# A MetaFormer pair of blocks on one core: the experts' weights spread in halves, and a variance computed on GpSimd

## The chip, the cores and the metric

The kernel runs on one core of a Trainium2 chip. The metric is device time in microseconds of one execution; lower is better. The engines are named as in the profile: PE (TensorE; PEld are its weight loads), DVE (VectorE), ACT (ScalarE), POOL (GpSimd) and SP (SyncE, which issues DMAs).

## The reference

The input x has 256 x 256 positions (tokens) with 64 channels. Two blocks follow each other, each a triangular "conv" and a token mixer, with residuals. Only the last mixer, a mixture of experts, is touched by the change:

```python
x = x + _L0_conv_ref(_ln_c(x), ...)
t = t + _L0_ffn_ref(_ln_t(t), ...)          # a recurrent scan
x = x + _L1_conv_ref(_ln_c(x), ...)
t = t + _L1_ffn_ref(_ln_t(t), router_w, router_b, expert_w, expert_b)

def _L1_ffn_ref(x, router_w, router_b, expert_w, expert_b):
    B, N, D, C, E, K = (8, 4096, 64, 64, 8, 2)
    router_probs = jax.nn.softmax(x @ router_w + router_b, axis=-1)
    top_p, top_i = jax.lax.top_k(router_probs, K)
    top_p = top_p / jnp.sum(top_p, axis=-1, keepdims=True)
    expert_out = jnp.einsum('bnd,edc->bnec', x, expert_w) + expert_b
    gathered = jnp.take_along_axis(expert_out, top_i[..., None], axis=2)
    return jnp.einsum('bnk,bnkc->bnc', top_p, gathered)
```

`_ln_t` is a layer norm over the 64 channels: the mean is taken off and the result is divided by sqrt(variance + 1e-5). Each token then goes through its two best of eight experts, weighted by a softmax over those two.

## The kernel before

The program runs the stages one after the other: the first conv, the input of the scan, the scan and the second conv, and `experts` (from line 1383), the last 500 us or so, which alone is changed.

**Units and steps.** The experts work in 64 units of four rows (R = 4), 1,024 tokens each. Every engine runs the same sequence of steps s by its own function `step(s)`, and in a step it serves several units at different stages: DVE measures unit s + 11, POOL finds the scales of unit s + 10, ACT normalises unit s + 9, PE turns (`flip`) and rates unit s + 8, PE and DVE spread and scale unit s, PE applies the experts to unit s - 1, POOL finishes unit s - 2. Some work is done once for four units; which step of the four does it is told by the turn, s mod 4. The order on an engine is the order written in its `step`, and the engines meet by semaphores alone. The first 16 and the last 16 steps are written out, and those between run in a loop of eight steps.

**The layer norm.** DVE takes `bn_stats` of a unit (`measure`, in two parts, L1522) and, behind the second part, one small `tensor_scalar` that turns the sums into variance plus 1e-5 (`var`, 128 x 8, L1526). POOL raises it to the power -0.5 (`rstd`, L1638) and makes the shift (`lift`, L1641 and L1643) in `find_scales`. ACT applies both; for the first eight units (SHARED) DVE does half of that.

**The router.** PE's `rate` (L1833) makes the logits, ACT copies them, and once in four units DVE (`choose`, parts 0 to 3, in turns 0 and 1) and POOL (`weigh`, parts 0 to 3, in turns 0 to 2) find the two best experts and their shares, in small dependent steps that pass between the two engines. PE turns the shares (`turn_shares`, L1843, at the head of turn 3's step), ACT and DVE copy them as 16-bit halves into `wt16`.

**The experts.** `spread_out(u, g)` (L1860) multiplies rows of `wt16` with a matrix of ones and zeros, so that each token's weight for each expert stands in all 64 channels. It does so for four quarters of a unit at a time, named by FOURS[g] as pairs (h, i): i is the row of the unit and, at the same time, the strip of 32 rows of the array that the matmul uses (`select[32 * i:32 * i + 32, ...]`). Four PSUM banks, pb[0] to pb[3], take one quarter each; that is 4 x 4 = 16 matmuls of 32 x 128 weights and 128 columns. DVE's `scale_inputs` (L1578) multiplies two banks at once with the doubled inputs `xd` into `xe`, so that it reads the banks in two pairs, k = 0 and 1. A unit therefore has two spreads (g = 0, 1) and four ex_xe. Before a spread PE waits until both pairs of the last one are read:

```python
FOURS = [[(0, 0), (0, 2), (1, 1), (1, 3)], [(1, 0), (1, 2), (0, 1), (0, 3)]]
if g or (u - 1).real:
    pe.wait_ge(xe_made, u.n * PAIRS + g * 2)
```

`add_experts` (L1876) multiplies `xe` with the experts' matrices and adds over the experts, in two halves of four matmuls each; ACT copies the sum to `yt`, `turn_outputs` (L1888) turns it back to tokens, ACT copies it (`take_turned`, L1785), POOL adds the residual (`finish`, L1691), and ACT issues the store.

PE's step is written in this order; the number of records in the profile is twice the number of matmuls where the data are 32-bit:

```python
if s.mod(4) == 3:
    turn_shares(s + 1)
add_experts(s - 1, 0); flip(s + 8); spread_out(s, 1); add_experts(s - 1, 1)
for u in rated(s):
    rate(u)
spread_out(s + 1, 0); turn_outputs(s - 1)
```

Of the kernel before, what the change touches and what calls it, by code (L numbers as in the profile page):

```python
# [18 lines left out]
ALU = mybir.AluOpType  # L19
# [5 lines left out]
C = 64  # L25
H = 2
R = 4
# [1356 lines left out]
def experts(nc, tag, x, packed, selector, out, ident, numbers):  # L1384
    T = H * R
    EP = E // 2
    F16 = mybir.dt.float16
    HALF = P // 2
    with Scope(nc, tag) as m:
# [3 lines left out]
        for name, width in EXPERT_PACK:  # L1393
# [14 lines left out]
        stats = [m.sb(f"stats{q}", [P, T, 3]) for q in range(4)]  # L1408
        var = [m.sb(f"var{q}", [P, T]) for q in range(4)]
# [27 lines left out]
        counted, var_made, scaled, multiplied, known, xn_made, xt_made, zt_made, l_made, l_copied = (  # L1437
            m.sem(n) for n in ("counted", "var_made", "scaled", "multiplied", "known", "xn_made", "xt_made", "zt_made", "l_made", "l_copied"))
        ranked, weighed, share_made, w_made, w_turned, w_copied, w_split = (
            m.sem(n) for n in ("ranked", "weighed", "share_made", "w_made", "w_turned", "w_copied", "w_split"))  # L1440
        spread_made = [m.sem(f"spread_made{q}") for q in range(2)]
        xe_made = m.sem("xe_made")
        xn_dve = m.sem("xn_dve")
        SHARED = 8
        RAMP = -3
        e_made, y_copied, y_turned, turned_copied, out_made, seen = (
            m.sem(n) for n in ("e_made", "y_copied", "y_turned", "turned_copied", "out_made", "seen"))
        RANK_STEPS, WEIGH_STEPS = 8, 6
        PAIRS = R * H // 2
        FOURS = [[(0, 0), (0, 2), (1, 1), (1, 3)], [(1, 0), (1, 2), (0, 1), (0, 3)]]  # L1450
# [8 lines left out]
        def row_block(u):  # L1459
            return bass.ds(u.n * R, R)  # L1460

        def rated(s):

            if s.looped or s.n > RAMP + 1:
                return [s + 8]
            return [s + 7] if s.n <= RAMP else [s + 7, s + 8]

        with nc.Block() as block:
# [43 lines left out]
            def _(dve):  # L1512
                def measure(u, part):
                    if not u.real:
                        return
                    q = u.mod(4)
                    if part == 0:
                        if (u - 4).real:
                            dve.wait_ge(multiplied, u.n - 3)
                        dve.wait_ge(x_in[u.mod(8)], u.div(8) * 16 + 16)  # L1520
                    for i in (2 * part, 2 * part + 1):
                        dve.bn_stats(stats[q][:, i * H:(i + 1) * H, :].rearrange("p t s -> p (t s)"),  # L1522
                                     xs[u.mod(8)][:, :, i, :].rearrange("p h c -> p c h")).then_inc(counted, 1)
                    if part == 1:
                        dve.wait_ge(counted, (u.n + 1) * R)
                        dve.tensor_scalar(var[q][:], stats[q][:, :, 2], 1.0 / C, 1e-5, ALU.mult, ALU.add  # L1526
                                          ).then_inc(var_made, 1)
# [99 lines left out]
            def _(pool):  # L1627
                def find_scales(u):

                    if not u.real:  # L1630
                        return
                    q = u.mod(4)
                    pool.wait_ge(var_made, u.n + 1)
                    if (u - 4).real:
                        pool.wait_ge(xn_made, u.n - 3)
                        if not u.looped and u.n - 4 < SHARED:
                            pool.wait_ge(xn_dve, u.n - 3)
                    pool.tensor_tensor(rstd[q][:], var[q][:], numbers[:, 0:1].to_broadcast([P, T]), ALU.pow  # L1638
                                       ).then_inc(scaled, 1)
                    pool.wait_ge(scaled, u.n + 1)  # L1640
                    pool.tensor_tensor(lift[q][:], stats[q][:, :, 1], rstd[q][:], ALU.mult).then_inc(multiplied, 1)  # L1641
                    pool.wait_ge(multiplied, u.n + 1)
                    pool.tensor_tensor(lift[q][:], numbers[:, 1:2].to_broadcast([P, T]), lift[q][:], ALU.subtract  # L1643
                                       ).then_inc(known, 1)
# [163 lines left out]
            def _(pe):  # L1808
                def flip(u):
                    if not u.real:  # L1810
                        return
                    pe.wait_ge(xn_made, u.n + 1)
                    if not u.looped and u.n < SHARED:
                        pe.wait_ge(xn_dve, u.n + 1)
                    if (u - 1).real:
                        pe.wait_ge(zt_made, u.n)
                    for i in range(R):
                        ins = pe.transpose(tp[:, i * P:(i + 1) * P], xn[u.mod(2)][:, i].rearrange("p h c -> p (h c)"),  # L1818
                                           ident[:])
                    ins.then_inc(xt_made, 1)  # L1820

                def rate(u):
                    if not u.real:
                        return
                    pe.wait_ge(zt_made, u.n + 1)
                    if not u.looped and u.n == 0:
                        pe.wait_ge(weights_made, 2)
                    if (u - 1).real:
                        pe.wait_ge(l_copied, u.n)
                    if u.mod(4) == 3 and (u - 7).real:  # L1830
                        pe.wait_ge(w_split, u.div(4, -7) + 1)
                    for i in range(R):
                        ins = pe.matmul(rt[:, i * H * E:(i + 1) * H * E], xt[u.mod(4)][:, i * P:(i + 1) * P], router[:],  # L1833
                                        start=True, stop=True)
                    ins.then_inc(l_made, 1)

                def turn_shares(u):
                    if not u.real:
                        return
                    pe.wait_ge(w_made, u.div(4) + 1)  # L1840
                    pe.wait_ge(l_copied, u.n + 7 if u.looped else min(u.n + 7, G))
                    for k in range(4):
                        ins = pe.transpose(rt[:, k * P:(k + 1) * P],  # L1843
                                           shares[:, k * R:(k + 1) * R].rearrange("p q l x -> p (q l x)"), ident[:])
                    ins.then_inc(w_turned, 1)

                def spread_out(u, g):

                    if not u.real:
                        return  # L1850
                    if g == 0:
                        pe.wait_ge(w_split, u.div(4) + 1)
                        pe.sem_inc(seen, 1)
                    if g or (u - 1).real:
                        pe.wait_ge(xe_made, u.n * PAIRS + g * 2)
                        pe.sem_inc(seen, 1)
                    rows = wt16[(u.base // 4) % 2][:, u.mod(4) * P:(u.mod(4) + 1) * P]
                    for e in range(EP):
                        for k, (h, i) in enumerate(FOURS[g]):
                            ins = pe.matmul(pb[k][:, e * P:(e + 1) * P], select[32 * i:32 * i + 32, h, e, :],  # L1860
                                            rows[32 * i:32 * i + 32, :], start=True, stop=True)
                            if e == EP - 1 and k % 2:
                                ins.then_inc(spread_made[k // 2], 1)

                def add_experts(u, half):
                    if not u.real:
                        return
                    if half == 0:
                        pe.wait_ge(xe_made, (u.n + 1) * PAIRS)
                        pe.sem_inc(seen, 1)  # L1870
                        if (u - 1).real:
                            pe.wait_ge(y_copied, u.n)
                            pe.sem_inc(seen, 1)
                    for e in range(half * EP // 2, (half + 1) * EP // 2):
                        for h in range(H):
                            ins = pe.matmul(po[h * HALF:(h + 1) * HALF, :], expert[:, e, :], xe[u.mod(2)][:, e, h, :],  # L1876
                                            start=e == 0, stop=e == EP - 1)
                            if e == EP - 1:
                                ins.then_inc(e_made, 1)
# [19 lines left out]
                def step(s):  # L1899
                    if s.mod(4) == 3:  # L1900
                        turn_shares(s + 1)
                    add_experts(s - 1, 0)
                    flip(s + 8)
                    spread_out(s, 1)
                    add_experts(s - 1, 1)
                    for u in rated(s):
                        rate(u)
                    if not s.looped and s.n == -8:
                        fold()
                    spread_out(s + 1, 0)  # L1910
                    turn_outputs(s - 1)

                run(pe, step)


# [169 lines left out]
```

## Time and profile before

| | before |
|---|---|
| median of 3 runs | 1831.16 us (1826.32 to 1834.92) |
| the profiled execution: time | 1833.2 us |
| the profiled execution: span, first to last instruction | 1831.4 us |
| PE busy over the span | 1597.8 us (87%) |
| DVE busy | 1402.7 us (77%) |
| ACT busy | 1200.4 us (66%) |
| POOL busy | 1009.2 us (55%) |
| mean granted clock of PE, of full speed | 0.963 |

The shares are of the whole program; the experts take the last quarter of it. In the profile a matmul's end is modelled, so matmuls of neighbouring groups overlap by some hundredths of a microsecond, and the time that a group costs is read from its start to the start of the next group. A row of the timeline merges neighbours of one kind and gives their start, the time that they cover and their number; the bracket behind it tells how long the engine stood idle ahead and what released it. For an engine's own view the chosen stretch is named with the rows.

### The profile page before, as it was taken

The numbers are of one execution on the slowest core, as the hardware profiler recorded it, in microseconds if no ns is written. First come the engines' busy times: TensorE is split into PE (matmuls) and PEld (weight loads), VectorE is DVE, ScalarE is ACT, GpSimd is POOL, SyncE is SP. The second block draws the span as 40 slices with busy tenths as digits, with TensorE's granted clock in tenths as the row PEclk, the third lists the DMA queues.
The fourth block names the chain that finished last, engine by engine and source line by source line (L and its number), as shares of the span: only waits on it lengthen the run. The fifth ranks groups of instructions, "written<-read, shape, count | busy, mean of one in ns | idle before, by whom it ended". The sixth has DMA issues, their size and how long they took to land. (4 is left out here: it accounts for less than half of the span.)

```text
span 1831.4 us, 38162 instructions
## 1 busy us (share of the span) xinstructions
PE 1597.8 (87%) x10716; PEld 1043.2 (57%) x10716; DVE 1402.7 (77%) x4523; ACT 1200.4 (66%) x2952; POOL 1009.2 (55%) x1722
## 2 busy tenths in 40 slices
PE   6999989897859979789999989996859999999997
PEld 3444458775745567655555577875744444444442
DVE  7999840455969978799999811567859999999985
ACT  6999956332749978568888844335756666666641
POOL 6888840244767700067777710456855666666642
PEclk9999999999989989889999999999958999999999
DMA  4787774688995373058987764888965666666642
GB/s 147 203 218 211 199 212 119 197 277 283 314 317 163 114 271 153 11 169 232 256 245 230 219 196 131 276 268 288 377 193 157 188 185 183 188 184 187 174 139 81
DMA packets 387912, 373.41 MB, mean 204 GB/s; under 512 B 155040, under 2 KB 303264, under 8 KB 385696
## 3 DMA queue, kind: packets, MB, share of 16 engines
q1 hardware_dynamic: 334368, 302.23, 55.7%
q10 hardware_dynamic: 53376, 69.22, 11.1%
q8 instruction: 71, 1.16, 0.3%
q14 instruction: 97, 0.79, 0.2%
HBM read 186.80 MB, written 150.99 MB: 184 GB/s over the span
## 5 line engine op out<-in xcount | busy, mean ns | idle before, releaser
L584 PE MATMUL cp_pv<-conv_weight,cp_zt 64*128 64x320 f32 x2048 | 364.1, 464 | 34.0 <-DVE cp_b_stage L366 24.5
L1578 DVE TENSOR_TENSOR ex_xe<-ex_spread,ex_xd 128x1024 f32<-128x1024 f32 x256 | 301.0, 1217 | 28.9 <-PE ex_spread L1860 28.9
L364 DVE SCALAR_TENSOR_TENSOR a_res<-cp_pv,cp_mask,cp_sig 128x64 f32<-128x64 f32 x1024 | 263.7, 321 | 46.7 <-ACT cp_sig L523 38.4
L523 ACT ACTIVATE cp_sig<-cp_pv 128x384 f32<-128x384 f32 x512 | 243.1, 490 | 70.6 <-PE cp_pv L584 65.2
L584 PEld LDWEIGHTS cp_pv<-conv_weight,cp_zt 64*128 64x128 f32 x2048 | 175.2, 186 | 166.1 <-issue 142.5
L1876 PE MATMUL ex_po<-ex_xe,ex_expert 128*64 128x512 f32 x1024 | 251.2, 612 | 0.0
L794 PE MATMUL cp_pv<-a_res,cc_room 128*128 128x256 f32 x896 | 209.2, 384 | 20.5 <-DMA cc_room<-b_scratch 17.5
L503 ACT ACTIVATE cp_xn<-cp_x,cp_lift,cp_rstd 128x64 f32<-128x64 f32 x512 | 195.7, 438 | 32.5 <-POOL cp_lift L449 32.5
L794 PEld LDWEIGHTS cp_pv<-a_res,cc_room 128*128 128x128 f32 x896 | 170.6, 196 | 45.4 <-DMA cc_room<-b_scratch 26.0
L906 POOL TENSOR_TENSOR cc_p<-cc_p,cc_room 128x512 f32<-128x512 f32 x64 | 104.1, 1626 | 146.7 <-DVE cc_room L875 144.9
L1723 ACT ACTIVATE ex_xn<-ex_x,ex_lift,ex_rstd 128x64 f32<-128x64 f32 x480 | 171.5, 429 | 8.6 <-POOL ex_lift L1643 8.6
L1691 POOL TENSOR_TENSOR ex_rest<-ex_turned,ex_rest 128x512 f32<-128x512 f32 x64 | 81.6, 1275 | 171.2 <-ACT ex_turned L1785 171.2
L478 POOL TENSOR_TENSOR cp_b_stage<-cp_b_stage,cp_mask 128x256 f32<-128x256 f32 x256 | 151.6, 613 | 35.5 <-DVE cp_b_stage L366 35.5
L841 DVE BATCH_NORM_STATS2 cc_stats<-cc_p 128x6 f32<-128x128 f32 x256 | 54.8, 279 | 126.2 <-ACT cc_p L924 126.0
L366 DVE TENSOR_TENSOR cp_b_stage<-cp_pv,cp_sig 128x128 f32<-128x128 f32 x512 | 144.6, 282 | 0.0
L330 DVE BATCH_NORM_STATS2 cp_stats<-cp_x 128x6 f32<-128x128 f32 x512 | 112.4, 282 | 5.7 <-DMA cp_x<-in_x 3.5
L1876 PEld LDWEIGHTS ex_po<-ex_xe,ex_expert 128*64 128x64 f32 x1024 | 62.8, 137 | 92.4 <-issue 86.0
L1638 POOL TENSOR_TENSOR ex_rstd<-ex_var,numbers 128x8 f32<-128x8 f32 x64 | 105.1, 1643 | 10.7 <-DVE ex_var L1526 10.7
L433 POOL TENSOR_TENSOR cp_root<-cp_guess 128x32 f32<-128x32 f32 x32 | 7.7, 240 | 184.5 <-DVE cp_guess L348 184.5
L1301 DVE SCALAR_TENSOR_TENSOR cp_pv<-a_res,conv_scale,cp_pv 128x128 f32<-128x128 f32 x320 | 92.9, 352 | 16.6 <-PE cp_pv L1280 15.2
L906 POOL TENSOR_TENSOR cc_p<-cc_p,a_res 128x512 f32<-128x512 f32 x64 | 90.3, 1420 | 16.9 <-DVE a_res L875 12.8
L924 ACT ACTIVATE a_res<-cp_pv 128x512 f32<-128x512 f32 x64 | 38.2, 597 | 90.9 <-PE cp_pv L794 86.4
(212 smaller groups left out, 3283.6 us busy)
## 6 DMA issues: line engine op xcount, KB each, us to landing
gate_scratch<-cp_sig SPq DMA_DIRECT2D x128, 256.0 KB, 2.8
cc_room<-b_scratch SPq DMA_DIRECT2D x128, 256.0 KB, 3.1
ex_xd<-ex_xt SPq DMA_DIRECT2D x256, 128.0 KB, 2.7
b_scratch<-cp_b_stage SPq DMA_DIRECT2D x120, 256.0 KB, 3.9
cp_x<-in_x SPq DMA_DIRECT2D x64, 256.0 KB, 3.4
cc_room<-gate_scratch ACTq DMA_DIRECT2D x64, 256.0 KB, 4.2
cc_p<-in_x SPq DMA_DIRECT2D x64, 256.0 KB, 4.5
after_conv<-cc_p ACTq DMA_DIRECT2D x64, 256.0 KB, 3.8
```

Source lines behind the costliest of these rows:

```text
L330: ins = dve.bn_stats(stats[q][:, u.mod(4), i * H:(i + 1) * H, :].rearrange("p t s -> p (t s)"), xs[u.mod(8)][:, :, i, :].rearrange("p h c ...
L364: dve.scalar_tensor_tensor(a_res[:, h, :, row], bank[:, h, 3 * C:4 * C], mask_sb[:, h, row:row + 1], sig[u.mod(2)][:, 0, h, i, :], ALU.mul ...
L366: dve.tensor_tensor(b_stage[:, (u.base // PER) % 2, :, :, u.mod(PER) * R + i, :], bank[:, :, 4 * C:5 * C].rearrange("p h (n c) -> p h n c" ...
L478: ins = pool.tensor_tensor(at, at, over(mask_sb[:, h, row_block(u)], CH).unsqueeze(1) .to_broadcast([P, CHUNKS, R, CH]), ALU.mult)
L503: ins = act.activation(xn[u.mod(3)][:, i, 0, :], xs[u.mod(8)][:, 0, i, :], ACT.Identity, scale=rstd[q][:, k, i * H:i * H + 1], bias=lift[q ...
L523: act.activation(sig[u.mod(2)][:, :, :, i, :].rearrange("p k h c -> p h k c"), pv[slot(u, i)][:, :, 0:3 * C].rearrange("p h (k c) -> p h k ...
L584: pe.matmul(pv[slot(u, i)][:, h, 0:COLS], zt[u.mod(2)][half, i * P:(i + 1) * P], weight[half, :], start=True, stop=True).then_inc(v_made, 1)
L794: ins = pe.matmul(sum_bank(k)[:, c * N:(c + 1) * N], b[:, half, :, c], a_res[:, half, k % CHUNKS * CH + c, :], start=half == 0, stop=half ...
L906: pool.tensor_tensor(x_rows(n), x_rows(n), gate_room(n).rearrange("p (i c) -> p i c", c=C), ALU.add).then_inc(added, 1)
L1578: dve.tensor_tensor(xe[u.mod(2)][:, :, h, :].rearrange("p e (i t) -> p e i t", t=P)[:, :, i::2, :], spread[:, 2 * k:2 * k + 2, :].rearrang ...
L1723: ins = act.activation(xn[u.mod(2)][:, i, h, :], xs[u.mod(8)][:, h, i, :], ACT.Identity, scale=rstd[q][:, t:t + 1], bias=lift[q][:, t:t + 1])
L1876: ins = pe.matmul(po[h * HALF:(h + 1) * HALF, :], expert[:, e, :], xe[u.mod(2)][:, e, h, :], start=e == 0, stop=e == EP - 1)
```

## The change

Two things are changed in `experts`.

The spread is cut in two. `spread_out(u, g, pair)` sends the 8 matmuls of one pair of banks, waits for that pair alone to have been read, and signals that pair with its last matmul. PE's step calls it four times instead of two: the two halves of the unit's second spread stand around `flip`, and the two halves of the next unit's first spread stand around `rate`, whose own place is kept. A half that comes ahead of `rate` has its wait ahead of `rate` too.

The variance is moved. For units past the first eight, POOL itself waits for `bn_stats` and makes `var` at the head of `find_scales`; the first eight stay with DVE.

```diff
+        def early(u):
+            return not u.looped and u.n < SHARED
...
-                    if part == 1:
+                    if part == 1 and early(u):
                         dve.wait_ge(counted, (u.n + 1) * R)
                         dve.tensor_scalar(var[q][:], stats[q][:, :, 2], 1.0 / C, 1e-5, ALU.mult, ALU.add
                                           ).then_inc(var_made, 1)
...
-                    pool.wait_ge(var_made, u.n + 1)
+                    if early(u):
+                        pool.wait_ge(var_made, u.n + 1)
+                    else:
+                        pool.wait_ge(counted, (u.n + 1) * R)
+                        pool.sem_inc(seen, 1)
+                        pool.tensor_scalar(var[q][:], stats[q][:, :, 2], 1.0 / C, 1e-5, ALU.mult, ALU.add
+                                           ).then_inc(var_made, 1)
+                        pool.wait_ge(var_made, u.n + 1)
...
-                def spread_out(u, g):
+                def spread_out(u, g, pair):
...
-                    if g == 0:
+                    if g == 0 and pair == 0:
                         pe.wait_ge(w_split, u.div(4) + 1)
                         pe.sem_inc(seen, 1)
                     if g or (u - 1).real:
-                        pe.wait_ge(xe_made, u.n * PAIRS + g * 2)
+                        pe.wait_ge(xe_made, u.n * PAIRS + g * 2 + pair - 1)
                         pe.sem_inc(seen, 1)
...
                     for e in range(EP):
-                        for k, (h, i) in enumerate(FOURS[g]):
+                        for k in (2 * pair, 2 * pair + 1):
+                            h, i = FOURS[g][k]
                             ins = pe.matmul(pb[k][:, e * P:(e + 1) * P], select[32 * i:32 * i + 32, h, e, :],
                                             rows[32 * i:32 * i + 32, :], start=True, stop=True)
-                            if e == EP - 1 and k % 2:
-                                ins.then_inc(spread_made[k // 2], 1)
+                    ins.then_inc(spread_made[pair], 1)
...
                     add_experts(s - 1, 0)
+                    spread_out(s, 1, 0)
                     flip(s + 8)
-                    spread_out(s, 1)
+                    spread_out(s, 1, 1)
                     add_experts(s - 1, 1)
+                    spread_out(s + 1, 0, 0)
                     for u in rated(s):
                         rate(u)
...
-                    spread_out(s + 1, 0)
+                    spread_out(s + 1, 0, 1)
                     turn_outputs(s - 1)
```

On PE, inside the loop, one step of the kernel before has these rows (ex_po is add_experts, ex_tp flip, ex_spread the spread, ex_routing rate, ex_tb turn_outputs; REGISTER_ALU and ISA rows work out and make waits):

```order
L1876 MATMUL ex_po<-ex_xe,ex_expert 64x512 x4
L1812 REGISTER_ALU
L1818 MATMUL ex_tp<-ident,ex_xn 128x128 x4
L1855 REGISTER_ALU
L1860 MATMUL ex_spread<-ex_wt,ex_select 128x128 x16
L1876 MATMUL ex_po<-ex_xe,ex_expert 64x512 x4
L1833 MATMUL ex_routing<-ex_router,ex_xt 128x16 x4
L1855 ISA
L1860 MATMUL ex_spread<-ex_wt,ex_select 128x128 x16
L1888 MATMUL ex_tb<-ident,ex_yt 128x128 x4
```

The same step of the changed kernel, up to the last half of a spread:

```order
L1887 MATMUL ex_po<-ex_xe,ex_expert 64x512 x4
L1866 REGISTER_ALU
L1872 MATMUL ex_spread<-ex_wt,ex_select 128x128 x8
L1823 REGISTER_ALU
L1829 MATMUL ex_tp<-ident,ex_xn 128x128 x4
L1866 REGISTER_ALU
L1872 MATMUL ex_spread<-ex_wt,ex_select 128x128 x8
L1887 MATMUL ex_po<-ex_xe,ex_expert 64x512 x4
L1866 ISA
L1872 MATMUL ex_spread<-ex_wt,ex_select 128x128 x8
L1844 MATMUL ex_routing<-ex_router,ex_xt 128x16 x4
L1872 MATMUL ex_spread<-ex_wt,ex_select 128x128 x8
```

Each 16 has become two 8s with other work between them, and a half stands directly behind each add_experts.

On POOL, in the step of turn 0, `finish`, `find_scales` and the router's first part stand so before (ex_rest is finish, ex_below the router's part):

```order
L1691 TENSOR_TENSOR ex_rest<-ex_turned,ex_rest 128x4x2x64
L1633 REGISTER_ALU
L1635 REGISTER_ALU
L1638 TENSOR_TENSOR ex_rstd<-ex_var,numbers 128x8
L1641 TENSOR_TENSOR ex_lift<-ex_stats,ex_rstd 128x8
L1643 TENSOR_TENSOR ex_lift<-numbers,ex_lift 128x8
L1653 ISA
L1659 TENSOR_TENSOR ex_below<-ex_logit,ex_top 128x256
```

and so in the changed kernel:

```order
L1702 TENSOR_TENSOR ex_rest<-ex_turned,ex_rest 128x4x2x64
L1640 ISA
L1642 TENSOR_SCALAR ex_var<-ex_stats 128x8
L1646 REGISTER_ALU
L1649 TENSOR_TENSOR ex_rstd<-ex_var,numbers 128x8
L1652 TENSOR_TENSOR ex_lift<-ex_stats,ex_rstd 128x8
L1654 TENSOR_TENSOR ex_lift<-numbers,ex_lift 128x8
L1664 ISA
L1670 TENSOR_TENSOR ex_below<-ex_logit,ex_top 128x256
```

One instruction is added, behind finish and ahead of rstd and of the router's part.

## Rows read from the trace of the kernel before

**Rows 1.** Stretches: length, busy time and instructions of each engine, PE's granted clock, DMA

```profile
1371.70:1372.30 0.60, 0.60 (x18) 0.39 (x17) 0.00 (x0) 0.47 (x3) 0.00 (x0) 0.50 0.88 195
1400.00:1744.00 344.00, 329.56 (x3159) 163.75 (x3159) 325.18 (x548) 237.18 (x619) 219.21 (x278) 1.00 0.65 184
```

**Rows 2.** Timeline of PE, 1564.6 to 1587 us: start, time covered, line, operation

```profile
1564.68 0.65 PE L1843 MATMUL ex_routing<-ident,ex_shares 128*128 128x128 f32 x4
1565.26 1.94 PE L1876 MATMUL ex_po<-ex_xe,ex_expert 128*64 128x512 f32 x8
...
1571.83 1.94 PE L1876 MATMUL ex_po<-ex_xe,ex_expert 128*64 128x512 f32 x8
1573.70 0.66 PE L1818 MATMUL ex_tp<-ident,ex_xn 128*128 128x128 f32 x4
1574.29 0.40 PE L1860 MATMUL ex_spread<-ex_wt,ex_select 32*128 32x128 f16 x16
1574.62 1.94 PE L1876 MATMUL ex_po<-ex_xe,ex_expert 128*64 128x512 f32 x8
1576.49 1.07 PE L1833 MATMUL ex_routing<-ex_router,ex_xt 128*128 128x16 f32 x8
1577.49 0.40 PE L1860 MATMUL ex_spread<-ex_wt,ex_select 32*128 32x128 f16 x16
1577.82 0.66 PE L1888 MATMUL ex_tb<-ident,ex_yt 128*128 128x128 f32 x4
1578.41 1.94 PE L1876 MATMUL ex_po<-ex_xe,ex_expert 128*64 128x512 f32 x8
...
1585.16 0.40 PE L1860 MATMUL ex_spread<-ex_wt,ex_select 32*128 32x128 f16 x16 [0.52 <-DVE ex_xe L1578]
```

**Rows 3.** Instructions of line 1843 from 1400 to 1741: duration, first and last start

```profile
L1843 PE MATMUL ex_routing<-ident,ex_shares x48: 272/273/328, 1422.9 to 1735.1; 128*128 128x128 f32 x48
```

**Rows 4.** PE's waits from 1400 to 1740: total, times, longest

```profile
PE ex_spread L1860 <- DVE ex_xe L1578: 14.3, 36, 0.5
```

**Rows 5.** Timeline of PE, stretches from 1567.70 to 1567.77 and to 1567.88

```profile
1567.71 0.23 PE L1860 MATMUL ex_spread<-ex_wt,ex_select 32*128 32x128 f16 x4
...
1567.71 0.35 PE L1860 MATMUL ex_spread<-ex_wt,ex_select 32*128 32x128 f16 x12
```

**Rows 6.** Timeline of PE in the ramp, 1371.6 to 1388

```profile
1371.72 0.61 PE L1860 MATMUL ex_spread<-ex_wt,ex_select 32*128 32x128 f16 x16
1372.27 1.12 PE L1818 MATMUL ex_tp<-ident,ex_xn 128*128 128x128 f32 x4
```

**Rows 7.** DVE by line, 1400 to 1740: busy, mean ns, idle before, releaser

```profile
L1578 DVE TENSOR_TENSOR ex_xe<-ex_spread,ex_xd 128x1024 f32<-128x1024 f32 x193 | 226.9, 1216 | 12.2 <-PE ex_spread L1860 12.2
...
L1526 DVE TENSOR_SCALAR ex_var<-ex_stats 128x8 f32<-128x8 f32 x48 | 17.0, 353 | 1.7
```

**Rows 8.** Timelines of ACT and POOL in the same step of turn 1

```profile
1578.51 0.60 ACT L1785 ACTIVATE ex_turned<-ex_tb 128x512 f32<-128x512 f32 x1 [0.70 <-PE ex_tb L1888]
...
1581.11 0.73 POOL L1667 TENSOR_TENSOR ex_below<-ex_below,ex_second 128x256 f32<-128x256 f32 x1
```

**Rows 9.** Timeline of DVE in that step

```profile
1581.87 0.42 DVE L1554 TENSOR_REDUCE ex_gap<-ex_below 128x32 f32<-128x256 f32 x1 [0.24 <-POOL ex_below L1667]
...
1582.67 2.35 DVE L1578 TENSOR_TENSOR ex_xe<-ex_spread,ex_xd 128x1024 f32<-128x1024 f32 x2
```

**Rows 10.** POOL by line, 1400 to 1740

```profile
L1641 POOL TENSOR_TENSOR ex_lift<-ex_stats,ex_rstd 128x8 f32<-128x8 f32 x48 | 9.7, 203 | 3.8
```

**Rows 11.** Timeline of PE in the tail, 1808.8 to 1821

```profile
1808.88 1.94 PE L1876 MATMUL ex_po<-ex_xe,ex_expert 128*64 128x512 f32 x8
...
1814.85 1.94 PE L1876 MATMUL ex_po<-ex_xe,ex_expert 128*64 128x512 f32 x8
...
1819.96 0.65 PE L1888 MATMUL ex_tb<-ident,ex_yt 128*128 128x128 f32 x4 [0.72 <-ACT ex_yt L1771]
```

**Rows 12.** Weight loads of line 1860, 1400 to 1740: minimum, median and maximum in ns

```profile
L1860 PEld LDWEIGHTS ex_spread<-ex_wt,ex_select x1536: 90/93/95, 1400.8 to 1737.9; 32*128 32x128 f16 x192
```

## The prediction

> **What bounds the kernel now.** The change touches only the last stage, the experts, so I read that stage alone. The first view is the table of busy time by stretch: from 1400 to 1744 us the stage repeats itself at the full granted clock, and in it PE is busy 329.6 of 344 us and DVE 325.2, while POOL has 219.2 [rows 1]. Two engines that near to full cannot be told apart by shares, so the next view is PE's timeline, which shows that PE sets the pace and where it stands still. In a step of turn 0 every group of matmuls follows the last without a pause, from 1571.83 to 1578.41: 6.58 us for add_experts (1.87), flip (0.59), spread (0.33), add_experts (1.87), rate (1.00), spread (0.33), turn_outputs (0.59) [rows 2]. Turn 3 has turn_shares ahead of it, 0.58 more. Four steps without a pause would be 4 x 6.58 + 0.58 = 26.90 us. The line of turn_shares tells how long they do take: twelve sets of four begin from 1422.9 to 1735.1, the last stamp being that of the fourth matmul, 0.33 into its set, so 11 cycles in 311.9 us, 28.35 each [rows 3]. PE therefore loses 28.35 - 26.90 = **1.45 us per cycle** of four steps. The list of PE's waits names one cause, a spread waiting for ex_xe on DVE, 36 times in 12 cycles [rows 4]; one is the 0.52 in turn 1 [rows 2]. That 1.45 us, 5% of a cycle, is all that earlier spreads can win in this stretch.
>
> **What the halves cost PE.** The matmuls stay the same in number, 16 to a spread, and the question is what 8 of them cost. Two stretches that end at different points of one spread show 4 matmuls by 1567.77 and 12 by 1567.88 [rows 5]: they run in rounds of four, about 0.057 us apart, one matmul in each of the four strips of 32 rows. From start to next start a spread takes 0.33 to 0.34 [rows 2]: four rounds, the last begun some 0.18 in, with 0.15 from there to the next group, of which about 0.09 is a pause. The ramp has the same 16 at a granted clock of 0.5 (1.2 GHz) [rows 1]: 0.55 us to the next group [rows 6], about 0.05 more for each of four rounds, so a round is the time in which a strip streams, not the issue of its instructions. FOURS gives each pair of banks two strips: (0,0),(0,2) use strips 0 and 2, (1,1),(1,3) strips 1 and 3. A half then sends 8 matmuls through two strips, **four rounds again**, with a pause of its own. I take 0.33 us for a half, as for a whole spread now, since its rounds are the same; the lower bound is its share of the count, 0.17, and the upper is 0.40, should the new neighbours (a spread straight behind add_experts, which no row has) need a dearer pause. The Trainium skill (TensorEngine Tiling (Array Packing), Key Properties) says that changing the tiling mode drains TensorE, which speaks against splitting; the trace agrees, with its pause of about 0.09 behind a spread. A step gains four halves and loses two wholes: 4 x 0.33 - 2 x 0.33 = +0.66 us. With 54 full steps (s = 2 to 55, those that flip and rate as well) that is 54 x 0.66 = **+35.6 us**.
>
> **What the halves give back.** A step without a pause becomes 7.24 us. DVE's work is 325.2 / 344 x 28.35 = 26.8 us per cycle, of it 4 x 0.35 for ex_var [rows 1, 7], so 25.4 afterwards against PE's 4 x 7.24 + 0.58 = 29.5. Each pair of banks is refilled while DVE reads the other, and walked through turns 0, 2 and 3 every ex_xe ends ahead of the half that wants it (the nearest is turn 2, by 0.2 us). So the 1.45 us per cycle go: 13.5 cycles x 1.45 = **-19.6 us**.
>
> **The new wait.** Turn 1 is different. When turn_outputs has ended, ACT copies (from 1578.51), POOL adds, multiplies and subtracts (to 1581.84) [rows 8], and only then can DVE take ex_gap, for which it already waits 0.24 us; ex_work follows, and two ex_xe from 1582.67 to 1585.02 [rows 9]. The first of the two takes 1.22 [rows 7], to 1583.89, which is 5.48 us after the step's add_experts at 1578.41; a spread starts 0.14 behind an ex_xe (1585.16 after 1585.02 [rows 2, 9]), so 5.62. This chain begins with turn_outputs, and the change doesn't shorten it. PE now asks for its result behind rate and needs both ex_xe; afterwards the first half of the next unit's spread stands ahead of rate and is reached at 1.87 + 0.33 + 0.59 + 0.33 + 1.87 = 4.99. So PE waits 0.63 there, with rate, the other half, turn_outputs and the next add_experts queued behind it, and ACT's logits and turned behind those. 13 steps: **+8.2 us**.
>
> **The variance.** On DVE it is 353 ns [rows 7]; on POOL it should cost what its neighbours of 128x8 cost, 203 ns and 0.08 idle before it [rows 10]. Taken from DVE it gains nothing, since PE is late everywhere but in turn 1, where the chain above rules; were DVE the last, 0.35 x 54 = 19 us would be its worth. On POOL it stands behind finish and weigh's part 1 and ahead of rstd, so turn 1's chain isn't delayed; in turn 0 ex_below comes 0.28 later, when DVE is only just reaching its second round of choosing. Without that cover it would cost 0.28 x 14 = 4 us. I take 0, between -1 and +4. No DMA is moved, and SP's queue is untouched.
>
> **Ramp and tail.** In the last eight steps nothing flips or rates, and PE and DVE take turns: 5.97 us a step (1808.88 to 1814.85). Afterwards PE would have 1.87 + 0.33 + 0.33 + 1.87, then the copy of ex_yt, for which the last turn_outputs waits 0.72 behind add_experts' end (0.79 beyond the 1.87) [rows 11], then 0.59: 5.78, so -0.2 x 8 = -1.6. In the ramp, at half clock, five whole spreads become ten halves of up to 0.55: +2.7 at most, part of it under waits; I take +1.4.
>
> Sum: 35.6 - 19.6 + 8.2 - 1.6 + 1.4 = **+24.0 us**. The profiled execution has a span of 1831.4 and a time of 1833.2; the median of the runs is 1831.16, 2.0 below that time. On the median: 1831.2 + 24.0 = 1855 (+1.3%).
>
> **Rivals.**
> 1. *Half the matmuls, half the price* (faster). If strips were not what a round waits for, a half would cost 0.17, PE's floor would stay at 26.90, and the waits would go but for turn 1: 5.62 + 0.17 + 1.00 + 0.17 + 0.59 = 7.55, 0.97 over 6.58. Cycle 27.87, -0.48 x 13.5 = -6.5; tail steps of 5.46 give -4: 1821. It decides at a half of about 0.22 us: 54 x (4 x 0.22 - 0.66) = 11.9 and turn 1's wait of 10.9 against 19.6 and 3.3 in the tail. For it: the count of matmuls doesn't change. Against it: the rounds of four, and that they stretch with the clock [rows 5, 6].
> 2. *Turn 1 doesn't wait.* If the chain through POOL ran earlier, the 8.2 fall away: 1847. For it: little; ACT's copy already starts as soon as turn_outputs ends.
> 3. *Dearer pauses.* Halves of 0.40: 54 x 0.94 = 50.8, turn 1's wait 0.49 x 13 = 6.4, the rest as above: +37, 1868. For it: the neighbours that no row has.
> 4. *Loads stop hiding.* A strip's next weights could wait until its own matmul has ended: a round would be a load, 93 ns [rows 12], and 0.057, a half 4 x 0.15 + 0.09 = 0.69, a step +2.10: 113.4 - 19.6 + 9 in the tail = +103, 1934. Against it: now, too, every strip is loaded and used once in each round, and rounds are 0.057 apart [rows 5]. The Trainium skill (TensorE: Matmul & The Clock Gate, Part 3) says that a weight load overlaps matmuls in flight only where the row group differs; the trace doesn't agree, by those rounds.
> 5. *Between*: halves of 0.22 to 0.27, or waits that go further than I see: 1831 to 1840, no change that can be told.
>
> **How the numbers follow.** Forecast 0.58 (its own range 1849 to 1861, from halves of 0.31 to 0.35 and the variance's bounds); rival 2 0.12; rival 3 0.10; rival 4 0.04; rival 1 0.07; rival 5 0.09. From 1843 to 1868 lie the forecast and rivals 2 and 3, 0.80. A measurement of this kernel can tell about 0.5%, 9 us, from no change. Slower by more: forecast and rivals 2, 3 and 4, 0.84; within: rival 5 and a piece of rival 1, 0.10; faster: the rest of rival 1, 0.06.
>
> **What would show it.** PE's timeline of the changed kernel: halves of 8 matmuls 0.33 from start to next start; steps of 7.2 without a pause in turns 0, 2 and 3; about 7.9 in turn 1, with a wait of 0.6 on ex_xe ahead of rate; sets of turn_shares 30.2 apart. DVE: the wait for ex_gap grows from 0.24 to over 1 us, as DVE arrives early; ex_var is left 8 times, with 56 on POOL at about 0.2. Halves of under 0.22, or a cycle under 28, would prove the cost of the halves wrong; steps above 7.4 in turn 0 would mean a pause or a wait that I don't see.

## The result, and the profile after

| | before | after |
|---|---|---|
| median of 4 runs each | 1833.04 us (1826.32 to 1836.37) | 1855.97 us (1852.57 to 1871.44) |
| ratio of the runs, 95% interval | | 1.0159 (1.0123 to 1.0194) |
| the profiled execution: time, span | 1833.2, 1831.4 us | 1856.68, 1854.8 us |
| PE busy over the span | 1597.8 us (87%) | 1644.1 us (89%) |
| DVE busy | 1402.7 us | 1395.4 us |
| ACT busy | 1200.4 us | 1204.5 us |
| POOL busy | 1009.2 us | 1022.6 us |
| mean granted clock of PE | 0.963 | 0.958 |

The changed kernel is slower: by 1.6% going by the ratio of all runs, which is 29 us of 1833 (the interval reaches from 22 to 36 us), and by 22.9 us going by the medians. The forecast was 1855 us, 24.0 above the median known then.

PE's timeline of the changed kernel, 1581.7 to 1597 us, over a whole step of turn 0 and most of the step of turn 1 behind it; the columns are start, time covered, line and operation, number of matmuls, and the idle time ahead with what ended it (this answers to [rows 2]):

```profile
1581.81 1.94 PE L1887 MATMUL ex_po<-ex_xe,ex_expert 128*64 128x512 f32 x8
1583.68 0.40 PE L1872 MATMUL ex_spread<-ex_wt,ex_select 32*128 32x128 f16 x8
1584.00 0.66 PE L1829 MATMUL ex_tp<-ident,ex_xn 128*128 128x128 f32 x4
1584.59 0.40 PE L1872 MATMUL ex_spread<-ex_wt,ex_select 32*128 32x128 f16 x8
1584.92 1.94 PE L1887 MATMUL ex_po<-ex_xe,ex_expert 128*64 128x512 f32 x8
1586.79 0.40 PE L1872 MATMUL ex_spread<-ex_wt,ex_select 32*128 32x128 f16 x8
1587.11 1.06 PE L1844 MATMUL ex_routing<-ex_router,ex_xt 128*128 128x16 f32 x8
1588.11 0.40 PE L1872 MATMUL ex_spread<-ex_wt,ex_select 32*128 32x128 f16 x8
1588.44 0.66 PE L1899 MATMUL ex_tb<-ident,ex_yt 128*128 128x128 f32 x4
1589.02 1.94 PE L1887 MATMUL ex_po<-ex_xe,ex_expert 128*64 128x512 f32 x8
...
1592.13 1.94 PE L1887 MATMUL ex_po<-ex_xe,ex_expert 128*64 128x512 f32 x8
1594.66 0.40 PE L1872 MATMUL ex_spread<-ex_wt,ex_select 32*128 32x128 f16 x8 [0.59 <-DVE ex_xe L1582]
1594.99 1.06 PE L1844 MATMUL ex_routing<-ex_router,ex_xt 128*128 128x16 f32 x8
...
1596.90 0.65 PE L1887 MATMUL ex_po<-ex_xe,ex_expert 128*64 128x512 f32 x2
```

A half of 8 matmuls covers 0.40 us and takes 0.32 to 0.33 to the next start, as much as 16 did before. The step of turn 0, 1581.81 to 1589.02, has no pause and lasts 7.21 us, against 6.58 of before. In turn 1 PE waits 0.59 ahead of rate; that step ends at 1596.90, 7.88 after it began (7.87 in most cycles). The last row is cut short by the end of the chosen stretch, as are others below that show fewer than 8 records of add_experts.

The same stretch by busy time (length, busy time and instructions of PE, PEld, DVE, ACT and POOL, PE's granted clock, DMA share and GB/s), which answers to the second line of [rows 1], with a short stretch that is spoken of further down:

```profile
1400.00:1744.00 344.00, 336.76 (x2926) 170.97 (x2924) 289.25 (x461) 219.00 (x574) 214.21 (x304) 0.99 0.61 172
1535.00:1538.30 3.30, 3.30 (x9) 0.77 (x8) 2.62 (x4) 1.91 (x5) 2.09 (x3) 0.50 0.83 183
```

PE went from 329.6 to 336.8 busy, DVE fell from 325.2 to 289.3. In the same 344 us PE sent 2,926 matmuls where it had sent 3,159: it is busier, and gets less done.

The waits from 1400 to 1770 (waiter, releaser: total, times, longest; compare [rows 4] and the first line of [rows 9]):

```profile
DVE ex_xe L1582 <- PE ex_spread L1872: 31.2, 52, 1.4
DVE ex_gap L1558 <- POOL ex_below L1678: 16.6, 12, 1.4
...
PE ex_spread L1872 <- DVE ex_xe L1582: 7.0, 12, 0.6
```

PE's wait for ex_xe is left once in a cycle, 12 times in 12, where it was three times; DVE now waits for PE and, in turn 1, 1.4 us for POOL's ex_below.

The tile ex_var over the whole program (durations in ns, minimum, median and maximum; first and last start):

```profile
L1642 POOL TENSOR_SCALAR ex_var<-ex_stats x56: 199/200/203, 1357.8 to 1776.8; 128x8 f32<-128x8 f32 x56
L1530 DVE TENSOR_SCALAR ex_var<-ex_stats x8: 171/172/301, 1332.1 to 1350.9; 128x8 f32<-128x8 f32 x8
```

**Step by step.** From one step's first add_experts to the next one's, so that turn_shares counts with turn 2, the steps and the cycle in us are:

| kernel | turn 3 | turn 0 | turn 1 | turn 2 | cycle |
|---|---|---|---|---|---|
| before | 6.57 | 6.57 | 7.67 | 7.48 to 7.55 | 28.35 |
| after | 7.21 | 7.21 | 7.87 | 7.97 | 30.27 |

Three cycles of after took 31.60 instead of 30.27; in each the granted clock fell to 0.5 for some 3.4 us.

**The account.** The 54 full steps took 382.0 us before (1387.69 to 1769.69) and 412.2 after (1383.76 to 1795.99): +30.2, of it 4.0 in the three falls. The tail is 2.9 shorter (58.8 against 61.7), the ramp 0.3 longer (56.4 against 56.1 from the first load to the second add_experts): +27.6. The stages ahead of the experts, which nobody touched, ran 4.2 us shorter in this profiled execution (the first load of the experts stands at 1327.4 instead of 1331.6; in the kernels below it lies between 1325.8 and 1334.9); so the spans differ by 23.4.

### The profile page after: what moved, and what is told of

The parts are those of the page before. It is cut to its first block and busy times, and to the rows that moved or that the text cites. A ratio compares the mean times of both kernels' runs of the same rounds, so it can differ in the third digit from the quotient of the medians.

```text
span 1854.8 us, 38369 instructions
## 1 busy us (share of the span) xinstructions
PE 1644.1 (89%) x10716; PEld 1078.0 (58%) x10716; DVE 1395.4 (75%) x4467; ACT 1204.5 (65%) x2952; POOL 1022.6 (55%) x1778
## 5 line engine op out<-in xcount | busy, mean ns | idle before, releaser
L1872 PEld LDWEIGHTS ex_spread<-ex_wt,ex_select 32*128 32x128 f16 x2048 | 57.3, 93 | 130.7 <-issue 129.1
L1872 PE MATMUL ex_spread<-ex_wt,ex_select 32*128 32x128 f16 x2048 | 99.6, 218 | 13.4 <-DVE ex_xe L1582 12.6
L1301 DVE SCALAR_TENSOR_TENSOR cp_pv<-a_res,conv_scale,cp_pv 128x128 f32<-128x128 f32 x320 | 97.7, 353 | 13.0 <-PE cp_pv L1280 8.7
```

## The experiments

**Theories.** Mine, from the prediction: (A) a half through two strips costs as much as a whole; (B) turn 1's wait is set by the chain turn_outputs, ACT, POOL, DVE; (C) the variance on POOL costs nothing. The rivals: what makes a half dear is its count or a pause (against A); a load of the same strip isn't hidden (against A); POOL is tight in some step, so that the variance costs there (against C). Where nothing else is said, an edit is made on the changed kernel.

### Only the halves

```diff
         def early(u):
-            return not u.looped and u.n < SHARED
+            return True
```

> Halves as in the changed kernel, the variance back on DVE for all units. Theory (the halves cost PE their strips' time, the variance is hidden): the time of the changed kernel, 1856 within 3 us, the same 7.2 us steps without a pause, about 7.9 in turn 1. Rival (the variance on POOL is what costs, through ex_shares and turn_shares): 1840 or less, with the halves nearly free.

1859.31 us (1853.64 to 1862.56) beside a before of 1828.73: ratio 1.0166 (1.0135 to 1.0197), which can't be told from the changed kernel's. The steps can: 7.21, 7.21, 7.86 and **7.65**, where the changed kernel has 7.97 in turn 2. That difference is the variance. The rival thus named the right place, and a far too large size. PE's timeline of this kernel at the end of a step of turn 2:

```profile
1577.16 0.66 PE L1899 MATMUL ex_tb<-ident,ex_yt 128*128 128x128 f32 x4
1577.65 0.60 PE L1854 MATMUL ex_routing<-ident,ex_shares 128*128 128x128 f32 x4
1578.18 1.08 PE L1887 MATMUL ex_po<-ex_xe,ex_expert 128*64 128x512 f32 x4
```

And of the changed kernel at the same place:

```profile
1573.25 0.66 PE L1899 MATMUL ex_tb<-ident,ex_yt 128*128 128x128 f32 x4
1574.01 0.65 PE L1854 MATMUL ex_routing<-ident,ex_shares 128*128 128x128 f32 x4
1574.59 0.65 PE L1887 MATMUL ex_po<-ex_xe,ex_expert 128*64 128x512 f32 x2
```

With the variance on DVE turn_outputs and turn_shares stand side by side, 0.49 + 0.53. With it on POOL turn_shares starts 0.76 behind turn_outputs and takes 0.58: +0.32 a cycle, 13.5 x 0.32 = 4.3 us. That is read from the steps alone; the times of the two kernels, with four runs each, don't show it. POOL's timeline of the changed kernel in that step shows what PE waits for:

```profile
1567.49 1.28 POOL L1702 TENSOR_TENSOR ex_rest<-ex_turned,ex_rest 128x512 f32<-128x512 f32 x1 [2.04 <-ACT ex_turned L1796]
1568.85 0.20 POOL L1642 TENSOR_SCALAR ex_var<-ex_stats 128x8 f32<-128x8 f32 x1
1569.14 1.64 POOL L1649 TENSOR_TENSOR ex_rstd<-ex_var,numbers 128x8 f32<-128x8 f32 x1
...
1572.60 1.27 POOL L1691 TENSOR_TENSOR ex_shares<-ex_first,ex_second 128x512 f32<-128x512 f32 x1
```

ex_shares ends at 1573.87 and turn_shares starts at 1574.01. Ahead of ex_shares stand finish, var, rstd, lift and two products. From finish's end (1568.77) to rstd's start (1569.14) pass 0.37 us; without var there, in the kernel of this experiment, rstd starts 0.04 before finish's modelled end:

```profile
1571.39 1.28 POOL L1702 TENSOR_TENSOR ex_rest<-ex_turned,ex_rest 128x512 f32<-128x512 f32 x1 [2.45 <-ACT ex_turned L1796]
1572.63 1.65 POOL L1649 TENSOR_TENSOR ex_rstd<-ex_var,numbers 128x8 f32<-128x8 f32 x1
```

### Only the variance

The kernel before, with the first half of the change's diff (early, the variance in find_scales) and none of the second.

> Whole spreads as before, the variance on POOL past the first units. Theory: no change that can be told, 1826 to 1833 and about 3 us gained at most: in turn 1 the chain turn_outputs, ACT, POOL, ex_gap sets the end of the step and the variance isn't in it; turn 2's wait falls by some 0.2 us per cycle, and turn_shares may wait 0.1 more. Rival (POOL is tight and the added 0.28 us per unit is paid): slower, 1835 to 1845. Rival (DVE is the bound): faster by up to 0.35 us x 54 = 19 us, 1814.

1839.03 us (1837.16 to 1849.75): 1.0072 (1.0043 to 1.0101). **Theory C fell, and the rival was right.** The waits of PE and of its weight loads for ex_shares, from 1400 to 1740 us:

```profile
PE ex_routing L1854 <- POOL ex_shares L1691: 6.9, 10, 0.7
PEld ex_routing L1854 <- POOL ex_shares L1691: 4.6, 5, 0.9
```

PE and its loads wait for the same ex_shares, so the two lines don't add up to lost time; in the kernel before PE has no such wait, and its loads have 1.4 us in 7. What is lost is read from the step: turn 2 lasts 7.98 us here against 7.52 before, 0.46 x 13.5 = 6 us. Turn 1 is unchanged (7.69), but its waits are cut otherwise, 0.20 and 0.77 us where there had been 0.44 and 0.52. Four times the granted clock fell, three times behind the longer of these and once behind a wait of 0.70 for ex_shares; the four steps in which that shows are 3.7 us longer than their like (8.27 for 6.57 and three times 8.65 for 7.98). With the 6 that is nearly the 10.3 us between the medians. PE's timeline of this kernel in turn 1:

```profile
1609.82 0.40 PE L1871 MATMUL ex_spread<-ex_wt,ex_select 32*128 32x128 f16 x16 [0.20 <-DVE ex_xe L1582]
...
1613.85 0.40 PE L1871 MATMUL ex_spread<-ex_wt,ex_select 32*128 32x128 f16 x16 [0.77 <-DVE ex_xe L1582]
```

### Both halves of the next spread behind rate

This undoes one of the two cuts in the order.

```diff
                     add_experts(s - 1, 1)
-                    spread_out(s + 1, 0, 0)
                     for u in rated(s):
                         rate(u)
...
+                    spread_out(s + 1, 0, 0)
                     spread_out(s + 1, 0, 1)
```

> The changed kernel, but the first half of the next unit's spread stands behind rate, directly ahead of the second half; the halves around flip stay. Theory: two halves side by side use all four strips at once and cost together about 0.35 us, as one whole spread; steps of 6.9 instead of 7.2, no wait ahead of rate in turn 1, but the second half there still waits until 6.75 us into the step, so turn 1 takes about 7.7. Cycle 29.0 against 30.3, 18 us faster than the changed kernel: 1838. Rival (a half has a fixed price of 0.33 wherever it stands): steps of 7.2, only turn 1 shorter, 1851.

1846.17 us (1841.93 to 1851.51): 1.0103 (1.0071 to 1.0135), between the two figures. PE's timeline:

```profile
1566.62 0.65 PE L1854 MATMUL ex_routing<-ident,ex_shares 128*128 128x128 f32 x4 [0.42 <-POOL ex_shares L1691]
1567.20 1.94 PE L1887 MATMUL ex_po<-ex_xe,ex_expert 128*64 128x512 f32 x8
...
1573.18 0.42 PE L1872 MATMUL ex_spread<-ex_wt,ex_select 32*128 32x128 f16 x16
1573.53 0.66 PE L1899 MATMUL ex_tb<-ident,ex_yt 128*128 128x128 f32 x4
1574.12 1.94 PE L1887 MATMUL ex_po<-ex_xe,ex_expert 128*64 128x512 f32 x8
...
1587.82 0.40 PE L1872 MATMUL ex_spread<-ex_wt,ex_select 32*128 32x128 f16 x8 [0.41 <-DVE ex_xe L1582]
```

Two halves side by side cost 0.35 together, little more than one alone. Steps are 6.91 (1567.20 to 1574.12, 6.92), and turn 1 is 7.69, as expected. What the expectation lacked is again turn 2, with its 0.42 for ex_shares: **7.98 us**. PE's work in a step is 6.57, 6.91 and 7.21 in variance_only, here and in the changed kernel, and turn 2 lasts 7.98, 7.98 and 7.97. So PE doesn't set that step; the chain through POOL does.

### Halves that use all four strips

A half sends two of the four column blocks of each of the four banks, so that 8 matmuls go through four strips. Both pairs are then signalled by the second half, and the first half waits for both.

```diff
-                    if g or (u - 1).real:
-                        pe.wait_ge(xe_made, u.n * PAIRS + g * 2 + pair - 1)
+                    if pair == 0 and (g or (u - 1).real):
+                        pe.wait_ge(xe_made, u.n * PAIRS + g * 2)
...
-                    for e in range(EP):
-                        for k in (2 * pair, 2 * pair + 1):
-                            h, i = FOURS[g][k]
+                    for e in (2 * pair, 2 * pair + 1):
+                        for k, (h, i) in enumerate(FOURS[g]):
...
-                    ins.then_inc(spread_made[pair], 1)
+                            if e == EP - 1 and k % 2:
+                                ins.then_inc(spread_made[k // 2], 1)
```

> The same places and the same 8 matmuls per half, but a half takes two of the four expert pairs in all four banks, so its matmuls go through four strips instead of two; the first half waits for both pairs of banks. Theory (rounds by strips): a half has two rounds and costs 0.21 us from start to next start, against 0.33 with two strips. Rival (a price per matmul or a fixed price per group): 0.33 again. The whole is slower than the changed kernel all the same, about 1885, since the first half behind add_experts now waits for the last ex_xe in every step (some 0.5 us, over 1.5 in turn 1).

PE's timeline:

```profile
1544.19 0.29 PE L1871 MATMUL ex_spread<-ex_wt,ex_select 32*128 32x128 f16 x8
1544.41 1.94 PE L1887 MATMUL ex_po<-ex_xe,ex_expert 128*64 128x512 f32 x8
...
1555.82 0.29 PE L1871 MATMUL ex_spread<-ex_wt,ex_select 32*128 32x128 f16 x8 [1.79 <-DVE ex_xe L1582]
```

The same 8 matmuls, 0.22 us instead of 0.33, between the same neighbours. That decides A: the count is the same and the price is not, so it is the two strips that make the change's halves dear. They are not the whole of it: two four-strip halves cost 2 x 0.22 = 0.44, 0.11 more than a whole spread's 0.33, and that much a second group costs by itself. Of the 0.32 that the change adds per spread (2 x 0.326 - 0.33), 0.11 is the cut and 0.21 the strips. The whole kernel took 1911.21 us (one run), slower than expected, as both pairs are now late together: waits of 0.67 to 1.79 us, and 23 falls of the granted clock.

### POOL's part 1 of weigh ahead of finish

The chain of B is cut at its middle: in turn 1 POOL makes ex_below before it takes the copy of turn_outputs.

```diff
-                    finish(s - 2)
                     if turn == 1:
                         weigh(four, 1)
+                    finish(s - 2)
                     find_scales(s + 10)
```

> The changed kernel, but in turn 1 POOL does its part of the ranking (ex_second, ex_below) ahead of finish instead of behind it, so that ex_gap no longer waits for turn_outputs, ACT's copy and POOL's addition. Theory (that chain causes PE's wait of 0.6 us ahead of rate): turn 1 falls from 7.87 to 7.21 us, 0.65 x 13 = 8.5 us less, 1847; turns 0 and 3 stay at 7.21, turn 2 at 7.97. Rival (the wait is DVE's own work): turn 1 stays above 7.6, 1853 or more.

1846.2 us (1842.1 to 1850.25) beside a before of 1830.04: 1.0086 (1.0056 to 1.0116). Turn 1 fell from 7.87 to 7.22, the list of waits from 1400 to 1740 has no line of PE's left, and the clock stayed at 1.00 from 1400 to 1744 us. PE's timeline of this kernel in turn 1, where the changed one waits ahead of its half:

```profile
1501.25 1.94 PE L1887 MATMUL ex_po<-ex_xe,ex_expert 128*64 128x512 f32 x8
1503.12 0.40 PE L1872 MATMUL ex_spread<-ex_wt,ex_select 32*128 32x128 f16 x8
```

B is shown. Turn 2 stayed at 7.98.

### The router's steps moved ahead in all three turns

The same for turn 2: POOL does weigh's part 3 behind finish and ahead of find_scales, and ACT does its own part of weigh at the head of the step, ahead of take_turned. This order was put on three kernels: the one before, the one before with the variance on POOL, and the changed one.

```diff
-                    finish(s - 2)
                     if turn == 1:
                         weigh(four, 1)
+                    finish(s - 2)
+                    if turn == 2:
+                        weigh(four, 3)
                     find_scales(s + 10)
...
-                    if turn == 2:
-                        weigh(four, 3)
...
                 def step(s):
                     turn = s.mod(4)
+                    if turn == 2:
+                        weigh(s + 2)
                     take_turned(s - 2)
...
-                    if turn == 2:
-                        weigh(s + 2)
```

> The kernel before (whole spreads, variance on DVE), with the ranking earlier on POOL: in turn 1 ahead of finish, and in turn 2 the shares ahead of find_scales, for which ACT makes its two sigmoids at the head of turn 2's step. Theory: turn 1 falls from 7.67 to about 7.4, as DVE is then held up by its own work alone, and turn 2 loses the wait of turn_shares (about 0.1): cycle 27.9, 6 us less than before, about 1824. Rival (POOL's order has nothing to do with it): the time of before.

> The same with the variance on POOL past the first units (whole spreads). Theory: with whole spreads the variance on POOL was paid in turn 2, where finish, variance, rstd and the shares stand ahead of turn_shares; with the shares ahead of find_scales that is over, and DVE has 0.3 us per unit less: turn 1 about 7.2, turn 2 about 7.1, cycle 27.4, 13 us less than before, about 1817. Rival (the variance costs on POOL wherever it stands): slower than the same kernel with the variance on DVE, 1828 or more.

> The changed kernel (halves, variance on POOL) with the same earlier ranking. Theory: no wait of PE is left, turns 0, 1 and 3 take 7.21 and turn 2 7.65 with turn_shares; cycle 29.3, still 0.9 over the kernel before, since the halves' strips alone set it: 1843. Rival (the halves were slow only by the waits of turns 1 and 2): about the time of the whole spreads with the same order, 1817 to 1824.

| with the router early | us (range) | ratio to before (interval) | turn 1, turn 2 |
|---|---|---|---|
| whole spreads, variance on DVE | 1822.61 (1817.44 to 1830.11) | 0.9960 (0.9932 to 0.9988) | 7.33, 7.31 |
| whole spreads, variance on POOL | **1819.93** (1807.66 to 1829.16) | 0.9938 (0.9911 to 0.9964) | 7.09, 7.30 |
| halves, variance on POOL | 1840.11 (1836.07 to 1848.37) | 1.0058 (1.0031 to 1.0084) | 7.22, 7.65 |

Cycles are 27.78, 27.53 and 29.30, against 27.9, 27.4 and 29.3 expected, and each rival fell. The second has the lowest median of this study, 0.6% below the kernel before; its lead over the first, 2.7 us, lies within the spread of the runs, though the steps show it. The variance on POOL now costs nothing in turn 2 (7.30 against 7.31) and takes 0.24 from turn 1. PE's waits from 1400 to 1740 in the first kernel:

```profile
PE ex_spread L1860 <- DVE ex_xe L1578: 10.2, 36, 0.4
```

in the second:

```profile
PE ex_spread L1871 <- DVE ex_xe L1582: 7.1, 36, 0.2
```

The third has no wait of PE's in its list; its busy time by stretch:

```profile
1400.00:1744.00 344.00, 344.00 (x3055) 177.47 (x3054) 303.63 (x484) 228.43 (x599) 227.61 (x318) 1.00 0.63 179
```

PE is busy for the whole 344.00 us, at the full clock, and the kernel is still 20 us slower than the second (1840.11 - 1819.93): what is left is the price of the halves, less the waits that the second still has.

## Why the prediction was right or wrong

- **What bounds the kernel: right, but for turn 2.** PE sets the pace in the other turns of both kernels: work added to it showed in the time, and the waits that were to go went. Turn 2 of the changed kernel is set by POOL.
- **The halves: right.** 0.326 us from start to start against a predicted 0.33, a step without a wait 7.21 against 7.24. That the strips count, and not the number of matmuls, is shown by the halves through four strips; a third of what the cut adds, 0.11 of 0.32, is the price of a second group, which the prediction had as the pause. Rival 1 (half the count, half the price) fell by that, and rival 3 by the size. Rival 4 fell too: the loads stay hidden although each strip is loaded and used in every round. The Trainium skill (TensorE: Matmul & The Clock Gate, Part 3) says that a load overlaps matmuls in flight only where the row group differs; the runs don't agree, and the measurement decides: by that rule a round would be longer than the 0.057 of [rows 5], and a half of four rounds 0.69 instead of 0.326. Rival 5 fell by the steps and the time.
- **The waits given back: right** for turns 0, 2 and 3; no spread waits there.
- **The new wait in turn 1: right.** Predicted 0.63, 7.87 for the step; measured 0.59 before the half and 7.87 for the step. That it is POOL's ex_below that comes late is shown by the kernel that moves it ahead (7.22, no wait). Rival 2 fell.
- **The variance: wrong.** The step that failed says that the variance on POOL "stands behind finish and weigh's part 1 and ahead of rstd, so turn 1's chain isn't delayed", delays ex_below by 0.28 in turn 0 where nothing waits for it, and is taken as 0. I walked POOL through turns 0 and 1 and not through turn 2, where the same 0.20 + 0.17 stand in front of ex_shares and PE's turn_shares is what comes next. It cost 0.32 us a cycle, 4.3 us in the changed kernel, and 6 on whole spreads. My upper bound of 4 came from turn 0, the wrong place, and was just short; both prices are read from the steps.
- **turn_shares: mis-sized.** I took 0.58 from [rows 2], a set that stood behind a wait. Side by side with turn_outputs the step grows by 0.44 alone (7.65 - 7.21). So the whole of turn 2, 7.97 against a predicted 7.24 + 0.58 = 7.82, is 0.15 too long, though the variance's cost is 0.32.
- **The granted clock: not seen.** It fell three times in the steady stretch of the changed kernel, 4.0 us in all; I had taken the stage as steady at full clock.
- **Tail and ramp: right in sign, mis-sized**: -2.9 against -1.6, as two halves side by side cost 0.35 and not 0.66, and +0.3 against +1.4.

The sum of +24.0 was near the 22.9 of the medians in part because the misses met. The full steps cost 30.2 against 24.2: 4.0 of the 6.0 too much are the clock, and 0.15 x 13.5 = 2.0 are turn 2. Against that stand 1.3 in the tail, 1.1 in the ramp, and 4.2 by which the earlier stages ran faster in that execution, which belong to no step of mine. Without those 4.2, which are luck, the experts alone grew by 27.6, and the ratio of the runs says 29: the sum is 4 to 5 us short of these, and the near hit on the medians flatters the steps behind it.

## What to carry to other kernels

Before cutting a group of small matmuls, count the rounds that each strip of the array streams, not the matmuls: a cut that leaves each piece half the strips left it the whole time here (0.326 us for 8 matmuls, 0.33 for 16). A small instruction moved to an engine that is half idle must be followed through every turn of the schedule, to the one place where that engine's chain ends last; moving the late chain's own work ahead of what it doesn't need took 0.7% from the changed kernel in turn 1 alone (1.0159 to 1.0086), and in all three turns gave the whole spreads the only gain over the kernel before. A step that lasts the same in kernels whose PE work differs isn't set by PE.

## What was unexpected of the hardware

**The clock fell in a stage that kept PE busy.** In the changed kernel's steady stretch the granted clock was 0.5 (1.2 GHz) three times, for some 3.4 us, from 1534.93, 1627.09 and 1719.25, each time a little over 2 us behind the wait of turn 1:

```profile
1532.79 0.40 PE L1872 MATMUL ex_spread<-ex_wt,ex_select 32*128 32x128 f16 x8 [0.59 <-DVE ex_xe L1582]
...
1535.08 3.54 PE L1887 MATMUL ex_po<-ex_xe,ex_expert 128*64 128x512 f32 x8
```

add_experts covers 3.54 us instead of 1.94, and the stretch from 1535.0 to 1538.3 has the clock 0.50 in the table of busy time above. In their full steps the other kernels had such falls too: three in halves_only (waits of 0.57), four in variance_only (0.70 and 0.77), 23 with the four-strip halves (0.67 and up to 1.79), and one with both halves behind rate, at 1765.80 behind a wait of 0.39. There was none in the full steps of the kernel before, with waits of up to 0.53, and none where the router came early, with waits of up to 0.45. Many waits brought no fall, and what decides wasn't tried.

**A 16-matmul spread and two halves in a row are nearly the same**: 0.33 and 0.35 us. In the tail of the changed kernel:

```profile
1834.59 0.42 PE L1872 MATMUL ex_spread<-ex_wt,ex_select 32*128 32x128 f16 x16
1834.94 1.94 PE L1887 MATMUL ex_po<-ex_xe,ex_expert 128*64 128x512 f32 x8
```

Two halves that use different strips overlap when nothing stands between them; with flip or rate between them each pays its four rounds and its pause.

**A mean hid a block.** The 353 ns of ex_var on DVE [rows 7] are a mean of two kinds. DVE's timeline of the kernel before has this ex_var in a step of turn 2:

```profile
1592.06 0.90 DVE L1526 TENSOR_SCALAR ex_var<-ex_stats 128x8 f32<-128x8 f32 x1
```

And POOL's timeline of the same kernel at that time:

```profile
1591.65 1.27 POOL L1680 TENSOR_TENSOR ex_shares<-ex_first,ex_second 128x512 f32<-128x512 f32 x1
```

ex_var ends at 1592.96, 0.04 us behind ex_shares; in the other turns it takes 0.17. In halves_only and in the first of the kernels with an early router, no ex_var from 1400 to 1740 us exceeds 174 ns. The Trainium skill (SBUF — State Buffer, SBUF: two separate sides) says that DVE and GpSimd share a pair of ports, a lock held for a whole instruction, which DVE takes in a two-port mode or with two inputs in SBUF. The rows of ex_var agree with it, if the instruction ran in such a mode, which no row tells. Those of ex_work, which has two inputs in SBUF, don't: in the kernel before it starts amid POOL's rstd and takes 0.42 us all the same, as in every cycle (424 or 425 ns). DVE's row and POOL's:

```profile
1582.32 0.42 DVE L1556 TENSOR_TENSOR ex_work<-ex_below,ex_gap 128x256 f32<-128x256 f32 x1
1581.79 1.65 POOL L1638 TENSOR_TENSOR ex_rstd<-ex_var,numbers 128x8 f32<-128x8 f32 x1
```

So what held ex_var up is argued from its end beside ex_shares' end, and no run here tried it by itself.
